# First attention: each head on its own 64 array rows

## The diff under test

Head 0 of a pair now has its three times 16 rows of keys and queries on array rows 0 to 47, head 1 on rows 64 to 111, each with two rows of maxima behind them. No zeros are stored any more, and a product uses 48 or 50 rows of its own half. Scores become two steps, H (head 1) and S (head 0); before each of them in turn one row-maximum product of the other head is issued, and the rest follows after PV. Up to 6 maxima go with a step and they run up to 52 ahead (before: 5 and 50). The mask on the diagonal is two products of 64 columns on the rows of the head. The product that clears the output bank is left out for units other than the first of a pair, where the first values start the sum themselves. The loads of a pair's operands are 12 (before: 9), and those of pair 2 and later are issued one unit earlier.

```diff
     HD = D // HEADS
     PART = 2 * HD
-    ROWS = 3 * PART
-    LOADED = 9 * 16
+    ROWS = 3 * HD
+    SIDE = P // 2
+    LOADED = 12 * 16
 
     STAGES = 4
 
     def __init__(self, nc, ctx, split):
         sb = lambda n, s, d: ctx.enter_context(nc.sbuf_tensor(n, s, d))
         self.split = split
-        self.keys, self.queries = sb("keys", [P, 2, T], F32R), sb("queries", [P, 2, 2, T], F32R)
+        self.keys, self.queries = sb("keys", [P, 2, T], F32R), sb("queries", [P, 2, T], F32R)
         self.wH, self.wL = (sb(n, [P, C, 4 * D], F32R) for n in ("projectH", "projectL"))
         self.s_store = [ctx.enter_context(nc.semaphore(f"store{i}")) for i in range(self.STAGES)]
         self.s_ops = [ctx.enter_context(nc.semaphore(f"ops{i}")) for i in range(2)]
 
     def clear(self, pool, signal):
-        pool.memset(self.queries[:].rearrange("p r h t -> p (r h t)").bitcast(F32), 0.0).then_inc(signal, 1)
-        pool.wait_ge(signal, 1)
-        pool.memset(self.keys[:].rearrange("p r t -> p (r t)")[self.ROWS:P].bitcast(F32), 1.0).then_inc(signal, 1)
+        for h in range(2):
+            late = slice(h * self.SIDE + P // 4, (h + 1) * self.SIDE)
+            pool.memset(self.keys[:].rearrange("p r t -> p (r t)")[late].bitcast(F32), 1.0).then_inc(signal, 1)
+
+    def side(self, t, h, extra=0):
+
+        return t[h * self.SIDE:h * self.SIDE + self.ROWS + extra]
 
     def load(self, sp, p):
         slot, done = p % 2, self.s_ops[p % 2]
-        mine = slice(p * self.PART, (p + 1) * self.PART)
-        for r, part in enumerate((0, 1, 0)):
-            sp.dma_start(self.keys[r * self.PART:(r + 1) * self.PART, slot, :].bitcast(F32),
-                         self.split[part, 1, mine, :]).then_inc(done, 16)
-        for r, part in enumerate((0, 0, 1)):
-            for h in range(2):
-                at, head = r * self.PART + h * self.HD, p * self.PART + h * self.HD
-                sp.dma_start(self.queries[at:at + self.HD, slot, h, :].bitcast(F32),
-                             self.split[part, 0, head:head + self.HD, :]).then_inc(done, 16)
+        for h in range(2):
+            mine = slice((2 * p + h) * self.HD, (2 * p + h + 1) * self.HD)
+            for r, part in enumerate((0, 1, 0)):
+                at = h * self.SIDE + r * self.HD
+                sp.dma_start(self.keys[at:at + self.HD, slot, :].bitcast(F32),
+                             self.split[part, 1, mine, :]).then_inc(done, 16)
+            for r, part in enumerate((0, 0, 1)):
+                at = h * self.SIDE + r * self.HD
+                sp.dma_start(self.queries[at:at + self.HD, slot, :].bitcast(F32),
+                             self.split[part, 0, mine, :]).then_inc(done, 16)
...
-            goal = min(len(maxima), max(near[-1], min(4 * s + 50, done + 5)))
+            goal = min(len(maxima), max(near[-1], min(4 * s + 52, done + 6)))
             new, settled, before, done = maxima[done:goal], before, done, goal
-            cut, rest = (len(new) + 2) // 4, 3 * len(new) // 4
             if s < len(double):
                 k, jj = double[s]
 
                 while turned < len(self.units) and (until[turned] <= settled or turned == k):
                     if until[turned] > before:
                         steps += new
-                        new, cut, rest = [], 0, 0
+                        new = []
                     steps.append(("R", turned))
                     turned += 1
-                steps += [("S", k, 2 * jj)] + new[:cut] + [("S", k, 2 * jj + 1)] + new[cut:rest]
-                new = new[rest:]
+                for j in (2 * jj, 2 * jj + 1):
+                    steps += new[:1] + [("H", k, j)] + new[1:2] + [("S", k, j)]
+                    new = new[2:]
...
-        causalB = sb("causalB", [P, P], BF16)
+        late = sb("late", [P, 2, P], BF16)
+        ahead = floats(sh.Y, 3 * NB // 4, 7 * NB // 8)[:, 0:3 * P].rearrange("p (n q) -> p n q", n=3)
...
-                            at = ROWS + 2 * h + x
-                            sp.dma_start(queries[at:at + 1, p % 2, h, qi * TQ:(qi + 1) * TQ].bitcast(F32),
+                            at = h * ops.SIDE + ROWS + x
+                            sp.dma_start(queries[at:at + 1, p % 2, qi * TQ:(qi + 1) * TQ].bitcast(F32),
...
-                    elif step[0] == "PV" and step[2] == 0 and step[1] % NQ == 1 and 2 <= step[1] // NQ + 1 < PAIRS:
+                    elif step[0] == "PV" and step[2] == 0 and step[1] % NQ == 0 and 2 <= step[1] // NQ + 1 < PAIRS:
...
+                for n in range(3):
+                    pool.memset(ahead[:, n, :], 0.0).then_inc(s_ones, 1)
+                pool.wait_ge(s_ones, 3)
+                for n, shift in enumerate((0, P // 2, -P // 2)):
+
+                    pool.affine_select(out=ahead[:, n, :], in_=ahead[:, n, :], compare_op=ALU.is_ge, fill=MASKED,
+                                       base=-shift, pattern=[[1, P]], channel_multiplier=-1).then_inc(s_ones, 1)
                 pool.memset(vp.rearrange("p r b h c -> p (r b h c)"), 0.0).then_inc(s_ones, 1)
-                pool.wait_ge(s_ones, 1)
+                pool.wait_ge(s_ones, 7)
                 for r in range(2):
                     z = pool.memset(vp[:, r, :, :, HD:VC], 1.0)
                 z.then_inc(s_ones, 1)
-                pool.wait_ge(s_ones, 2)
+                pool.wait_ge(s_ones, 8)
...
-                        wide = max(width, 2 * P)
-                        m = pe.matmul(out[:, 0:wide], queries[0:ROWS, p % 2, h, i * P:(i + 1) * P],
-                                  keys[0:ROWS, p % 2, c * TQ:c * TQ + wide], start=True, stop=(c < qi),
-                                  skip_group_check=True)
+                        m = pe.matmul(out[:, 0:max(width, 2 * P)], ops.side(queries, h)[:, p % 2, i * P:(i + 1) * P],
+                                      ops.side(keys, h)[:, p % 2, c * TQ:c * TQ + max(width, 2 * P)], start=True,
+                                      stop=(c < qi), skip_group_check=True)
                         if c == qi:
-                            m = pe.matmul(out[:, width - P:width], sh.identB[:], causalB[:], start=False, stop=True,
-                                      skip_group_check=True)
+                            mine = slice(h * P // 2, (h + 1) * P // 2)
+                            for a in range(2):
+                                at = width - P + a * P // 2
+                                m = pe.matmul(out[:, at:at + P // 2], late[mine, (h + a) % 2, :],
+                                              sh.identB[mine, mine], start=False, stop=(a == 1), skip_group_check=True)
...
-                    elif kind == "S":
+                    elif kind in ("H", "S"):
                         _, k, j = step
                         p, qi = plan.units[k]
-                        n, at = plan.at["S", step], min(offset(k, j), TQ - 2 * P)
-                        if j == 0:
+                        n, at = plan.at[kind, step], min(offset(k, j), TQ - 2 * P)
+                        h = 1 if kind == "H" else 0
+                        if h and j == 0:
 
                             pe.wait_ge(s_row[k % 2], 64 * (k // 2 + 1))
-                        if n >= 2:
+                        if h and n >= 2:
                             pe.wait_ge(s_exp, n - 1)
-                        for h in range(2):
-                            m = pe.matmul(S[:, n % 2, h, at:TQ], keys[0:ROWS + 4, p % 2, j * P:(j + 1) * P],
-                                          queries[0:ROWS + 4, p % 2, h, qi * TQ + at:(qi + 1) * TQ], start=True, stop=True)
-                        m.then_inc(s_scores, 1)
+                        m = pe.matmul(S[:, n % 2, h, at:TQ], ops.side(keys, h, 2)[:, p % 2, j * P:(j + 1) * P],
+                                      ops.side(queries, h, 2)[:, p % 2, qi * TQ + at:(qi + 1) * TQ],
+                                      start=True, stop=True)
+                        if not h:
+                            m.then_inc(s_scores, 1)
...
-                            pe.matmul(O[:], sh.zeros[:, 0:P], sh.zeros[:], start=True, stop=True)
+                            if qi == 0:
+                                pe.matmul(O[:], sh.zeros[:, 0:P], sh.zeros[:], start=True, stop=True)
...
-                                              probs[plan.at["S", ("S", k, j)] % len(probs)][:, h, at:TQ], start=False,
+                                              probs[plan.at["S", ("S", k, j)] % len(probs)][:, h, at:TQ], start=(jj == 0 and qi > 0),
...
-                dve.tensor_copy(causalB[:], sh.causal[:]).then_inc(s_masks, 1)
+                dve.wait_ge(s_ones, 6)
+                half = P // 2
+                dve.tensor_copy(late[:, 0, :], ahead[:, 0, :])
+                dve.tensor_copy(late[0:half, 1, :], ahead[0:half, 1, :])
+                dve.tensor_copy(late[half:P, 1, :], ahead[half:P, 2, :]).then_inc(s_masks, 1)
 
                 for h in range(2):
```

(12 more changed lines are left out.)

## What the kernel has to compute

```python
qkv = jnp.einsum('bsd,od->bso', x, w_project).reshape(b, s, 3, NUM_HEAD, HEAD_DIM)
qkv = jnp.transpose(qkv, (2, 0, 3, 1, 4))
q, k, v = (qkv[0], qkv[1], qkv[2])
att = jnp.einsum('bhqd,bhkd->bhqk', q, k) / math.sqrt(HEAD_DIM)
causal = jnp.triu(jnp.ones((s, s), dtype=bool), k=1)
att = jnp.where(causal[None, None, :, :], jnp.float32(-1000000000.0), att)
att = jax.nn.softmax(att, axis=-1)
out = jnp.einsum('bhqk,bhkd->bhqd', att, v)
```

## Where the time went without the edit

| what | before |
|---|---|
| time, median of 3 | 1386.07 us (1374.56 to 1411.13) |
| the profiled execution's own time | 1382.19 us |
| its span on the slowest core | 1380.5 us (1364.0 to 1380.5 us over the cores) |
| TensorE busy over the span | 1191.4 us (86%) |
| VectorE busy over the span | 844.3 us (61%) |
| ScalarE busy over the span | 643.3 us (47%) |
| row-maximum products (L1158) | x640, 249.9 us busy |
| score products (L1180) | x640, 200.4 us busy |
| maxima on VectorE (L1259) | x640, 369.1 us busy |

### One profiled run, no edit

The page is one execution under the profiler, slowest core; times in us unless marked ns, Lnnn a source line. Parts: engine busy times, 40 slices in busy tenths (PEclk is TensorE's granted clock), DMA queues, the critical chain, the costliest instruction groups (busy, mean ns, idle before and its releaser), DMA issues. The chain is left out here.

```text
span 1380.5 us, 20720 instructions; the slowest of 8 cores (1364.0 to 1380.5 us)
## 1 busy us (share of the span) xinstructions
PE 1191.4 (86%) x7328; PEld 879.9 (64%) x7352; DVE 844.3 (61%) x1823; ACT 643.3 (47%) x1062; POOL 247.6 (18%) x275
## 2 busy tenths in 40 slices
PE   3938999999999999998299993669999999985786
PEld 2824555555555555545188883558888888875675
DVE  4345677878787777843644558365555555543686
ACT  4402456555656555564632234334444444443544
POOL 3000001101010111100300003142212212201663
PEclk9855889999999999999599997779999999997999
DMA  3860002102020202000301000110111011004840
GB/s 103 194 130 1 1 2 47 35 14 47 1 47 2 47 2 47 2 2 10 89 9 24 24 16 1 42 44 1 32 32 31 1 32 32 16 1 139 219 150 8
DMA packets 38033, 57.90 MB, mean 42 GB/s; under 512 B 9579, under 2 KB 29869, under 8 KB 35501
## 3 DMA queue, kind: packets, MB, share of 16 engines
q1 hardware_dynamic: 37933, 56.57, 16.9%
HBM read 47.57 MB, written 8.72 MB: 41 GB/s over the span
## 5 line engine op out<-in xcount | busy, mean ns | idle before, releaser
L1259 DVE TENSOR_REDUCE n_pieces<-n_M 128x1 f32<-128x512 f32 (+3 forms) x640 | 369.1, 608 | 114.9 <-PE n_M L1158 65.3
L1158 PE MATMUL n_M<-keys,queries 96*128 96x512 f32 (+2 forms) x640 | 249.9, 433 | 17.5 <-DVE n_causalB L1244 17.2
L1158 PEld LDWEIGHTS n_M<-keys,queries 96*128 96x128 f32 x640 | 127.9, 202 | 151.8 <-DVE n_pieces L1259 119.7
L1180 PE MATMUL n_S<-queries,keys 100*128 100x512 f32 (+2 forms) x640 | 200.4, 398 | 10.1 <-DMA queries<-n_rows 9.5
L1233 ACT ACTIVATE N<-n_S 128x1024 f32<-128x1024 f32 (+3 forms) x160 | 135.2, 894 | 107.0 <-PE n_S L1180 106.9
L1233 ACT ACTIVATE X<-n_S 128x1024 f32<-128x1024 f32 (+3 forms) x160 | 134.8, 893 | 80.1 <-PE n_S L1180 80.1
L1180 PEld LDWEIGHTS n_S<-queries,keys 100*128 100x128 f32 x640 | 112.1, 198 | 30.5 <-DMA queries<-n_rows 10.3
L1543 PE MATMUL w_O<-w_rowsH,w_ptH 128*128 128x256 f32 x320 | 96.1, 300 | 3.5 <-DVE w_ptL L1726 2.8
L1619 ACT CAST w_ptH<-w_TR 128x512 fp32r<-128x512 f32 x80 | 46.8, 585 | 104.2 <-PE w_TR L1526 104.2
L1543 PE MATMUL w_O<-w_rowsH,w_ptL 128*128 128x256 f32 x320 | 90.1, 282 | 0.0
L1543 PE MATMUL w_O<-w_rowsL,w_ptH 128*128 128x256 f32 x320 | 90.0, 281 | 0.0
(11 more groups left out here) (282 smaller groups left out, 2590.3 us busy)
## 6 DMA issues: line engine op xcount, KB each, us to landing
split_qk<-f_stage SPq DMA_DIRECT2D x32, 256.0 KB, 6.4
e_wS<-in_expert_weights SPq DMA_DIRECT2D x4, 1920.0 KB, 22.6
keys<-split_qk SPq DMA_DIRECT2D x24, 256.0 KB, 4.3
queries<-split_qk SPq DMA_DIRECT2D x48, 128.0 KB, 6.8
X<-in_L_attn_x SPq DMA_DIRECT2D x8, 512.0 KB, 6.4
e_wS<-in_expert_weights SPq DMA_DIRECT2D x2, 1536.0 KB, 13.1
e_gate<-gates SPq DMA_DIRECT2D x4, 704.0 KB, 20.4
queries<-n_rows SPq DMA_DIRECT2D x128, 2.0 KB
```

The lines of the kernel that those rows point to most:

```text
L1158: m = pe.matmul(out[:, 0:wide], queries[0:ROWS, p % 2, h, i * P:(i + 1) * P], keys[0:ROWS, p % 2, c * TQ:c * TQ + wide], start=True, stop= ...
L1180: m = pe.matmul(S[:, n % 2, h, at:TQ], keys[0:ROWS + 4, p % 2, j * P:(j + 1) * P], queries[0:ROWS + 4, p % 2, h, qi * TQ + at:(qi + 1) * T ...
L1259: dve.tensor_reduce(pieces[:, k % 2, h, i % BQ, c:c + 1], src[:, 0:width], AX.X, ALU.max)\
```

## Forecast, written ahead of the run

TensorE was taken to bound the first attention, with VectorE limiting the gain: 1386 less 73 (row maxima) less 5 (tail) gives 1308 us, range 1284 to 1360.

## Measured

Change in run time: -2.5%.

The changed kernel takes 1345.05 us (median of 4) against 1381.38 us for the kernel before (4 runs), a ratio of 0.9754 with a 95% interval of 0.9718 to 0.979: about 36 us saved, where 78 were forecast and 1360 us was the upper end of the range. The profiled execution took 1346.11 us, with a span of 1344.4 us on the slowest core. Times of whole kernels are medians of all executions; ratios leave out the executions that a lower clock on one die made longer.

What follows compares the result with a forecast made beforehand.

Steps and rivals of the forecast that it cites:

- TensorE bounds the attention: First attention, row maxima formed (150 to 605 us): TensorE is the limit, busy 451.4 of 455 us, VectorE 351.7, ScalarE 259.7.
- Products on different halves run at the same time: Row-maximum and score products: neighbours on different halves of the array's rows overlap; 1280 products, worth about 235 us.
- VectorE then sets the pace and is busy 92% of the stretch of row maxima, 382 us, which saves 73: Stretch of row maxima: VectorE's 351.7 us at 92% busy gives 382 us, 73 saved, of at most 103.
- The overlap itself: Row-maximum and score products of the first attention: perfect overlap of the two halves would hide 117 us.
- VectorE's work cannot shrink: Row maxima: each maximum of 512 holds VectorE 688 ns, its 351.7 us stay, so at most 103 us can go.
- The tail gives 5 us: Tail of the first attention, 605 to 640 us: about 5 us saved, down towards ScalarE's 24.1 of 35 us.
- The split masks hide: Diagonal masks, 256 products of 231 ns, each split in two: they hide behind VectorE.
- The rival, no overlap because weight loads follow one another: Weight loads of 0.19 us run in turn; added masks cost 8 to 30 us, about 1405 us; within 2%: 0.14.

## Looking back

### Why the prediction was wrong

The forecast was 1308 us, 78 saved; 36 were. In what follows a pair is a pair of heads, an eighth of the first attention, worked in 20 steps; a step holds the scores of two key blocks, about four row maxima, and one round of value products. In four steps of a pair eight output products come on top, which turn a unit's finished sums. Paces are read from the traces where the granted clock was 1.0, unless another is named.

- *TensorE bounds the attention.* So it did: 100 of 100 us busy in a window of the kernel before.
- *Products on different halves run at the same time.* They do, starting 0.01 us apart. The Trainium skill, page "TensorE: Matmul & The Clock Gate", Part 3 on packing small matmuls, says that matmuls on different row groups overlap; this trace agrees. **This is the main cause of the gain**: one pair of heads takes 57.97 us instead of 63.73 at the same granted clock, 46 us over eight pairs. With the old operands and the new order of steps alone it took 65.43 us and the kernel gained nothing (ratio 1.0088). With both heads put on one half and all else as in the changed kernel, two steps of a pair took 13.52 us against 10.24 with two halves, both at half clock.
- *VectorE then sets the pace and is busy 92% of the stretch of row maxima, 382 us, which saves 73.* This step failed, and it is the largest part of the miss: 73 us were forecast from it and the pace at full clock gave 46, which is 27 of the 42 us. On the slowest core the stretch took 423 us, and VectorE's share went from 77 to 79%. The forecast took the larger of two engines' work for the time, nearly as if the other could always be ahead. VectorE is busy 46.70 us a pair. TensorE needs about 52.74, the pace when VectorE read only half the columns of each maximum. The two together took 57.97, more than either. Between them lie three PSUM banks, and TensorE follows the kernel's fixed order of steps: it cannot issue a maximum until a bank is free, which cost it 3.7 us a pair, against less than 0.1 us with VectorE's reads halved. While it does the value products (1.06 us) and the output products (1.08 us), VectorE uses up what lies in the banks and waits, once for 1.63 us. With two banks instead of three a usual step without output products grew from about 2.74 to 3.34 us, by about one maximum; so the depth of this ring is part of what sets the pace. Moving the output products to another place left a pair at 57.91 us: the wait went from one step to another.
- *The overlap itself.* Perfect overlap was worth 117 us; with VectorE's reads halved 88 were saved, of which at most 7.7 came from the 24 products that clear the output bank and are left out. This would have been enough for the 73, so it is not the step that failed.
- *VectorE's work cannot shrink.* It shrank a little, from 49.79 to 46.70 us busy a pair, as maxima that follow each other closely overlap at their ends (four took 2.48 us on core 0, not four times 682 ns).
- *The tail gives 5 us.* It gave 1.8: from the last row-maximum product to the end of the last output products it went from 31.1 to 29.3 us on core 0.
- *The split masks hide.* Without any masks a pair took 57.45 us, 0.52 less: nearly all of them hides.
- *The rival, no overlap because weight loads follow one another,* fell: weight loads of two halves start together too (346.79 and 346.80 us in the changed kernel).
- *Left out of the sum: the clock.* Over the stretch of the maxima on core 0, the granted clock averaged 0.955 before and 0.931 after, about 19 us more at half clock. At 0.35 us lost for each, that is some 7 us, an estimate: in the kernel with the output products moved, the same 15 steps took 66.57 us at half clock and 43.40 at full clock. That is about the step from 46 us at full clock to 40 us on core 0's attention (541.5 to 501.6 us). The span of that core fell by 34.7 us, as 2.5 us were added ahead of the first product and the rest behind the last.

The Trainium skill, page "TensorEngine Tiling (Array Packing)", section "PSUM Bottleneck", warns that tiling speeds up TensorE but not the emptying of PSUM. These traces agree, and add how: halving VectorE's reads of PSUM took a pair from 57.97 to 52.74 us, though VectorE had been only 80% busy.

Open: a ring of four banks was not tried. The kernel's three PSUM tensors take 3, 4 and 1 banks, and a fourth for the maxima would have to come from the scores. Nor was the gain of overlap at full clock measured by a kernel that differs in nothing else: the 46 us hold the split masks as well, and 24 clearing products of the output bank that are left out, at 0.32 us each up to the start of the next product at most 7.7 us (an estimate from the trace of the kernel before).

### What to carry to other kernels

When two engines hand work to each other through a few buffers and need nearly the same time (here 46.7 and 52.7 us), neither need alone is the time: price the loop, that is, what each does while the other holds all buffers, and read from a step of the timeline how long the consumer stays fed when the producer turns to other work. When products are cut to half of the array, see that they run in pairs: with the same products all on one half this kernel took 1795 us, not 1345. And compare such kernels step by step at one granted clock, as a change of order can lose to the clock what it does not lose in pace: moving the output products left the pace at 57.91 us a pair and the kernel took 1409 us.

### What was not expected of the hardware

Kernels in which TensorE was equally busy were granted different clocks. With all 48- and 50-row products on one half, one at a time, it stayed at 0.50 for the whole stretch of row maxima, with TensorE busy 99.53 of 100 us in a window; with 96- and 100-row products one at a time it was 1.00 in that window at 99.20. Kernels with 48- and 50-row products on two halves were in between, and small edits moved them: 0.94 in the changed kernel, 0.79 with the output products moved and 0.86 without masks, over some 450 to 500 us of core 0 each, at the same pace at full clock (57.97, 57.91 and 57.45 us a pair). In the changed kernel the whole loss on core 0 is one stretch at the start: the clock was at 0.50 when the first row-maximum product began and rose at 152 us, to stay at 1.00 to the last. In the kernel with the output products moved no wait of TensorE on core 0 was longer than 0.5 us between 200 and 600 us, and its clock fell there again and again. What decides this between 0.79 and 0.94 is not settled by these runs.
